# Write of the last unit but one behind the last reads, first tile by even and odd row pairs, one read DMA per unit

## The edit

The write of unit 62 (the last but one) is no longer issued when it is normalised. Its first half is issued once the first half of unit 63 is read, its second half once the second is. Units 5 to 62 are read with one 4 MB DMA each instead of four of 1 MB. In the first tile, the head of the combined kernel is made before the copy of the odd row pairs, and the first product is computed for the even row pairs (32 matmuls of 256 columns in place of 16 of 512, even ones first), waiting for the copies only before the odd ones.

```diff
+            def read_whole(n):
+                slot = (n - 1) % RING_IN
+                src = raw_of(n, 1)[:, 0, :, :, :].rearrange("c t q x -> t c q x")
+                sp.dma_start(read_tile[slot].rearrange("p (q x) -> p q x", q=G), src).then_inc(read_loaded[slot], 16)
...
             for n in range(1 + RING_IN, ALL_UNITS - 1):
                 sp.wait_ge(normalised, steps_until(n - RING_IN + 1))
-                read(n)
+                read_whole(n)
...
             split_head(0, 0, 0)
+            split_w_head(0)
             copy_head(0, 0)
-            split_w_head(0)
...
                         elif n == ALL_UNITS - 1:
                             act.wait_ge(last_half_loaded, 16 * QUAD)
+                        if n == ALL_UNITS - 1:
+                            act.wait_ge(normalised, steps_until(n))
+                            act.dma_start(rows_of(n - 1, 1)[half, 0, :, :, :],
+                                          ahead[:, 0, UNIT // 2 * half:UNIT // 2 * (half + 1)]).then_inc(tail_written, 16)
...
                             done += 1
+                        if tail == 0:
+                            continue
                         act.wait_ge(normalised, done)
...
             def first_tile():
 
                 pe.wait_ge(w_head_ready, 1)
-                pe.wait_ge(odd_head_low_ready, 1)
-                pe.wait_ge(odd_head_up_ready, 1)
-                for i, (w, part) in enumerate(((w_head, head), (w_rest, head), (w_head, rest))):
+                pe.wait_ge(head_ready, 1)
+                for odd in range(2):
+                    if odd:
+                        pe.wait_ge(odd_head_low_ready, 1)
+                        pe.wait_ge(odd_head_up_ready, 1)
+                    for bank in range(4):
+                        for s in range(TAPS):
+                            at = (ODD - 1, 0, ODD, 1)[s]
+                            nc.tensor.matmul(ps[:, bank, X * odd:X * (odd + 1)], w_head[:, s, :],
+                                             head[:, 0, 2 * bank + odd, at:at + X], start=(odd == 0 and s == 0), stop=False)
+                for i, (w, part) in ((1, (w_rest, head)), (2, (w_head, rest))):
                     if i == 1:
                         pe.wait_ge(w_rest_ready, 1)
```

More of the change, by code:

```diff
@@ L235, in dynamic_conv_batchnorm_relu, with reads_of @@
         TAIL_WRITES = HALVES + 2 * HALVES
+        def reads_of(n):
+            if (n, 0) in early_half:
+                return 0
+            return QUAD if n <= 2 or n == ALL_UNITS - 1 else 1
         def steps_until(n):
@@ L546, in _, with rows_of @@
                 act.wait_ge(raw_written[i], 16 * B * TILES // 2)
+            def rows_of(n, parts):
+                b, u = n // UNITS, n % UNITS
+                return out[b, QUAD * u:QUAD * (u + 1), :, :].rearrange("c (t h k r) x -> h k t c (r x)", t=TILES, h=HALVES, k=parts)
             done = 0
             for n in range(ALL_UNITS):
-                b, u = n // UNITS, n % UNITS
+                u = n % UNITS
                 slot = (n - 1) % RING_IN
@@ L557, in _ @@
                         if half == 0:
-                            rounds = sum(1 for m in range(1, n + 1) if (m - 1) % RING_IN == slot and (m, 0) not in early_half)
-                            act.wait_ge(read_loaded[slot], 16 * QUAD * rounds)
+                            act.wait_ge(read_loaded[slot], 16 * sum(reads_of(m) for m in range(1, n + 1) if (m - 1) % RING_IN == slot))
                         elif n == ALL_UNITS - 1:
                             act.wait_ge(last_half_loaded, 16 * QUAD)
+                        if n == ALL_UNITS - 1:
+                            act.wait_ge(normalised, steps_until(n))
+                            act.dma_start(rows_of(n - 1, 1)[half, 0, :, :, :],
+                                          ahead[:, 0, UNIT // 2 * half:UNIT // 2 * (half + 1)]).then_inc(tail_written, 16)
                         rows = slice(WIN // 2 * half, WIN // 2 * (half + 1))
@@ L574, in _ @@
                     parts = 2 if tail == 1 or (n == 0 and half == 0) else 1
-                    dst = out[b, QUAD * u:QUAD * (u + 1), :, :].rearrange("c (t h k r) x -> h k t c (r x)", t=TILES, h=HALVES, k=parts)
+                    dst = rows_of(n, parts)
                     rows = WIN // 2 // parts
@@ L844, in first_tile @@
                             last = nc.tensor.matmul(ps[:, bank, :], w[:, s, :], part[:, 0, 2 * bank:2 * bank + 2, at:at + X],
-                                                    start=(i == 0 and s == 0), stop=(i == 2 and s == TAPS - 1))
+                                                    start=False, stop=(i == 2 and s == TAPS - 1))
                         if i == 2 and bank % 2:
```

## The computation

```python
def conv_one(xi, wi):
    return lax.conv_general_dilated(xi[None], wi, window_strides=(1, 1), padding='SAME', ...)[0]

pooled = x.mean(axis=(2, 3))
att = jax.nn.softmax(pooled @ w_att.T + b_att, axis=1)
k_comb = jnp.einsum('bk,koiuv->boiuv', att, kernels)
out = jax.vmap(conv_one)(x, k_comb)
mean = out.mean(axis=(0, 2, 3))
var = out.var(axis=(0, 2, 3))
scale = (gamma * lax.rsqrt(var + EPS))[None, :, None, None]
out = (out - mean[None, :, None, None]) * scale + beta[None, :, None, None]
return jnp.maximum(out, 0.0)
```

## Baseline

| what | us |
|---|---|
| time, median of 3 (4196.64 to 4198.88) | 4196.95 |
| profiled execution, its own time | 4197.61 |
| its span | 4195.8 |
| PE busy in the span | 2877.9 |
| ACT busy in the span | 2713.6 |
| 2 MB write of a half unit, issue to landing (median) | 14.0 |
| 1 MB read into `ahead`, issue to landing (median) | 48.0 |

### Its profile

How to read it: one execution, slowest core, us unless ns; L and a number is a source line. 1 busy time by engine, 2 the same in 40 slices (tenths; PEclk the granted TensorE clock), 3 DMA queues, 4 the chain that set the end, 5 groups by cost and what they waited for, 6 DMA issues and landing times.

```text
span 4195.8 us, 43854 instructions
## 1 busy us (share of the span) xinstructions
PE 2877.9 (69%) x12354; PEld 2319.7 (55%) x12354; DVE 2387.5 (57%) x2240; ACT 2713.6 (65%) x1825; POOL 4.5 (0%) x14
## 2 busy tenths in 40 slices
PE   1999999999999999999999999999200000000000
PEld 1888888888878888888888888888200000000000
DVE  2878878888888788788888888887200000000000
ACT  7777777777777777777777777555544444444444
POOL 0000000000000000000000000000000000000000
PEclk6999999999999999999999999999655555555555
DMA  9988888898898889889888987865999999999999
GB/s 376 312 295 294 289 295 291 277 310 290 284 302 290 295 279 303 296 276 306 296 292 276 309 291 257 280 213 200 371 425 428 428 429 427 428 428 428 428 428 401
DMA packets 321056, 1376.54 MB, mean 328 GB/s; under 512 B 56193, under 2 KB 56449, under 8 KB 208001
## 3 DMA queue, kind: packets, MB, share of 16 engines
q1 hardware_dynamic: 264576, 839.06, 57.8%
q10 hardware_dynamic: 56448, 537.14, 32.3%
HBM read 838.06 MB, written 536.87 MB: 328 GB/s over the span
## 4 chain that ended last, share of the span: by engine, by line
PE 68%; DMA 19%; SPq 6%; ACT 5%; another core or an unknown queue 1%; ACTq 0%; issue 0%
PE ps L878 68%; DMA ahead<-raw_conv 11%; SPq L299 6%; DMA head<-raw_conv 6%; ACT arena L579 3%; DMA arena<-in_x_dram 1%; ACT x_tile L579 1%; SPq L379 0%; DMA out_dram<-x_tile 0%; ACTq L584 0%; DMA out_dram<-arena 0%; ACT arena L423 0%; PE ps L844 0%; ACT ahead L579 0%; DMA raw_conv<-arena 0%
## 5 line engine op out<-in xcount | busy, mean ns | idle before, releaser
L878 PE MATMUL ps<-head,w_head 128*128 128x512 f32 x4080 | 1116.2, 395 | 0.3
L878 PE MATMUL ps<-rest,w_head 128*128 128x512 f32 x4080 | 1115.8, 395 | 0.0
L878 PE MATMUL ps<-head,w_rest 128*128 128x512 f32 x4080 | 1115.2, 395 | 0.0
L669 DVE TENSOR_TENSOR rest<-x_tile,head 128x2560 fp32r<-128x2560 f32 x256 | 723.4, 2826 | 454.1 <-ACT head L440 452.9
L465 ACT ACTIVATE arena<-ps 128x1024 f32<-128x1024 f32 x512 | 520.3, 1016 | 563.4 <-PE ps L878 561.2
L878 PEld LDWEIGHTS ps<-head,w_head 128*128 128x128 f32 x4080 | 766.8, 188 | 185.2 <-issue 3.0
L878 PEld LDWEIGHTS ps<-rest,w_head 128*128 128x128 f32 x4080 | 765.5, 188 | 186.2 <-DVE rest L683 4.2
L878 PEld LDWEIGHTS ps<-head,w_rest 128*128 128x128 f32 x4080 | 767.0, 188 | 183.3 <-DVE w_rest L662 0.2
L440 ACT ACTIVATE head<-x_tile 128x2560 fp32r<-128x2560 f32 x256 | 645.0, 2520 | 181.7 <-ACT arena L465 169.8
L688 DVE BATCH_NORM_STATS2 stats<-arena 128x512 f32 (+1 forms) x1024 | 633.0, 681 | 10.5 <-ACT arena L465 2.8
L423 ACT ACTIVATE arena<-arena 128x2048 f32<-128x2048 f32 x255 | 488.7, 1917 | 25.5 <-DMA arena<-in_x_dram 20.4
(11 more groups left out here) (91 smaller groups left out, 225.7 us busy)
## 6 DMA issues: line engine op xcount, KB each, us to landing
arena<-in_x_dram SPq DMA_DIRECT2D x256, 1024.0 KB, 7.8
raw_conv<-arena ACTq DMA_DIRECT2D x256, 1024.0 KB, 5.7
x_tile<-in_x_dram SPq DMA_DIRECT2D x2040, 128.0 KB, 2.6
out_dram<-arena ACTq DMA_DIRECT2D x82, 2048.0 KB, 14.0
ahead<-raw_conv SPq DMA_DIRECT2D x128, 1024.0 KB, 48.0
out_dram<-x_tile ACTq DMA_DIRECT2D x41, 2048.0 KB, 14.0
head<-raw_conv SPq DMA_DIRECT2D x56, 1024.0 KB, 49.9
rest<-raw_conv SPq DMA_DIRECT2D x56, 1024.0 KB, 46.2
```

What stands on the lines that cost most here:

```text
L669: nc.vector.tensor_tensor(split_view(rest, slot), x_view(slot), split_view(head, slot).bitcast(F32), ALU.subtract).then_inc(rest_ready, 1)
L878: last = nc.tensor.matmul(ps[:, 4 * slot + bank, :], w[:, s, :], part[:, slot, 2 * bank:2 * bank + 2, at:at + X], start=(i == 0 and s == 0 ...
```

## On the chip

New time over old: 0.9979, so close to no change.

| what | before | after |
|---|---|---|
| median of 17 runs, us | 4198.88 (4196.64 to 4203.97) | 4190.94 (4189.51 to 4192.50) |
| span of the profiled execution, us | 4195.8 | 4188.5 |
| packets of SyncE's queue | 264576 | 261792 |
| 4 MB unit: reads, issue to landing (median), us | 46 to 50 (each of four) | 69.0 (the one) |

The ratio is 0.9979, with a 95% interval of 0.9973 to 0.9986: about 0.2% faster. Over 17 runs the median of before lies 1.9 us above that of its first three.

A forecast was written before the change was run, and what follows sets the result against it. The prediction took TensorE to bound the kernel until 2964 us, then the DMA engines, full at 428 GB/s in the second stage. From 4196.95 us, minus 4 (end) and 1 (start), it forecast 4192 us, range 4186 to 4197 us.

The forecast's parts named there:

- the step that was priced at nothing: Middle, second stage: one read for four moves the same bytes through already full engines, so no gain expected.
- The rival named for the slower side: Second stage: merged reads' partition-by-partition order costs full engines 1%, 12 us over 1230 us, so 4204 us; chance of slower 0.11.
- The end: Last 16.5 us, at 276 GB/s: withheld write lets reads land earlier, then fills the engines during ScalarE's work; some 4 us gained.
- The start: First tile: combined kernel's head made before the copy, TensorE starts at about 94.25 instead of 95.68; 0.5 to 1.4 us, say 1.

## Review

### Why the prediction was right in its total and wrong in its parts

4192 us was forecast, within 4186 to 4197, and 4190.94 measured. The total came near because the errors of its terms offset one another and the base had moved, which is luck. The chances put 0.69 on a change within 0.2% and 0.2 on a larger gain; the measured 0.21% (0.14 to 0.27%) lies on that border.

- **The main cause of the outcome is the step that was priced at nothing.** The prediction said that one read of 4 MB for four of 1 MB moves the same bytes through engines that are already full, so that nothing is to be had. With this read alone the kernel went from 4200.00 to 4193.34 us (ratio 0.9985, 0.9976 to 0.9994, so 2.5 to 10 us), and in the profiles the second stage from 1221.2 to 1218.1; the whole change gained 7.9 us. The engines' busy share was 1.01 with either, but from 3100 to 4100 us four kernels with one read per unit moved 429 GB/s each, and four kernels with four reads per unit over all 16 engines 427 or 428. A full busy share says that packets are always under way, not that as many bytes pass as could.
- **What is left as the reason is the number of DMAs per unit, and with it their size.** It isn't the order of the bytes: four reads in the merged order, each a quarter of the row of all 128 partitions, took 4198.79 us beside 4199.18. It isn't the earlier issue: one read issued a unit later took 4193.31 us beside 4199.52. A full queue as such is unlikely, though not excluded: four reads issued a unit later, when the queue had more room, took 4198.12 us, which is 3.45 us under the kernel before beside them (ratio 0.9993, 0.9984 to 1.0002), but they moved 428 GB/s as before. What happens in the engines with more DMAs is shown only in part. Each of these DMAs ends with 16 packets of 4 bytes, which take 9 ns each in the traces: from 3100 to 4100 us these packets of the reads took 1.84 us of each engine before and 0.47 with one read per unit. The difference is 0.14% of the time, about the size of the step from 428 to 429 GB/s; over 174 DMAs it makes 1.6 us. But a fixed price per DMA doesn't fit: 174 fewer gain 6.7 us, and sixteen reads per unit, 696 more, cost 6.1 us (4205.31 beside 4199.18); they spent 7.43 us on such packets in those 1000 us and still moved 427 GB/s, and in the last 40 us 309 instead of 360. The Trainium skill, DMA: Bandwidth & Descriptors, section "Rules for kernel authors", asks for 128 partitions and at least 1 MiB per DMA for full bandwidth. The four reads had 1 MiB each but 32 partitions; the four in quarter rows had both, and still gained nothing: 4 MB did.
- **The rival named for the slower side,** that the new order of the reads costs the full engines 1% and the kernel takes 4204 us, did not come: with the merged read, 429 GB/s were moved in the 500 us that moved 428 before.
- **The end was priced at 4 us, as a gain that doesn't depend on the other parts.** The prediction said that with the write of the last unit but one held back the last reads land earlier, and the write then fills the engines while ScalarE normalises the last unit. In the whole change that mechanism came: the engines were full until 4185 us, and the last 40 us moved 394 GB/s instead of 360, worth 3.2 us at 428 GB/s. The step that failed is the independence. With the write held back and still four reads per unit the last 40 us moved only 351 GB/s, and the kernel took 4199.77 us beside 4200.00: the write waits until the last reads of its half have landed, and ahead of it the engines' share fell to 0.42 over 4 us. In the whole change it was 1.04 there. Why the reads make this difference is not shown. Nor is the gain clear of noise in the total: with the merged read and the withheld write, but the old first tile, the kernel took 4193.82 us, no less than with the merged read alone, although in the profiles its second stage took 1215.5 us against 1218.1.
- **The start was right, as far as the profile shows it.** The head of the combined kernel was to be ready sooner, so that TensorE starts on the even row pairs 0.5 to 1.4 us earlier. TensorE began at 94.20 us instead of 95.68, and the second tile at 105.77 instead of 107.14, so 1.37 us; the half-size matmuls took 4.12 us for 4.00. At the end of the convolution 1.09 us were left of it: ScalarE took over TensorE's last result at 2962.84 us instead of 2963.93. In the totals it is not clear of noise: with the old first tile put back the kernel took 2.9 us more (4193.82), but the intervals of the two ratios overlap.
- **The base moved.** The forecast started from 4196.95 us, the median of three runs; over 17 it is 4198.88. The 5 us forecast were 7.9.

### What to carry to other kernels

Where DMA engines look full, compare the bytes that they move over a long stretch, and the time of a repeated unit: a busy share of 1.01 hid the difference between 428 and 429 GB/s here, and fewer, larger DMAs took it away. Compare two kernels at equal bytes: marks by unit showed 0.9 us at the end where the bytes showed about 3. Keep a dimension that 16 divides outermost when a transfer is cut (32 tiles here, and not 8). When a write is held back to let reads pass, look for what the engines do until those reads have landed.

### What the runs showed that was not expected

Cutting a read by tiles, with 8 outermost instead of 32, took the second stage from 428 to 285 GB/s and the kernel to 4767 us, while the same bytes cut by quarter rows took 4198.79 us. The first stage differs from run to run by more than the start was to gain: with the same old first tile the first normalising began between 2973.78 and 2978.60 us in ten profiles. The spread of the totals doesn't follow the number of reads: with four per unit 4195.42 to 4206.48 us over 21 runs, with one 4192.59 to 4194.87 over 11, but 4191.55 to 4199.59 over 11 with one read and the withheld write, and 4204.03 to 4207.57 over 11 with sixteen.
